# The order of TensorE's work within a step of a state-space layer: the gate projection moved from first place to behind the head products

**Profile.** One profiled execution on the slowest core, in us unless ns is written; L12 is line 12 of the kernel. 1 busy time (PEld: TensorE's weight loads), 2 busy tenths in 40 slices (PEclk: granted clock), 3 DMA queues, 4 the chain that ended last, 5 costly groups with the idle time before them and its releaser, 6 DMA issues. The chain is left out here.

```text
span 3737.5 us, 57730 instructions
## 1 busy us (share of the span) xinstructions
PE 3426.4 (92%) x18924; PEld 2853.2 (76%) x18924; DVE 2386.0 (64%) x3760; ACT 2026.4 (54%) x4236; POOL 774.4 (21%) x740
## 2 busy tenths in 40 slices
PE   4799999999999999999979999998489899999995
PEld 3588777777777787777867888887467678888884
DVE  5567556666565665666666777776766566666665
ACT  4466666666676666765654444443156444444441
POOL 3111120111211112111123333331211022222221
PEclk9899999999999999999989999999699899999998
DMA  2111100111010111011111100100100010100001
GB/s 65 53 37 42 37 21 26 37 42 37 27 31 26 43 37 32 26 31 37 37 64 31 46 29 30 40 29 4 49 1 0 17 42 29 46 30 29 29 12 43
DMA packets 112301, 123.93 MB, mean 33 GB/s; under 512 B 10261, under 2 KB 68010, under 8 KB 111994
## 3 DMA queue, kind: packets, MB, share of 16 engines
q1 hardware_dynamic: 111994, 120.04, 10.5%
HBM read 113.72 MB, written 6.29 MB: 32 GB/s over the span
## 5 line engine op out<-in xcount | busy, mean ns | idle before, releaser
L1536 POOL TENSOR_TENSOR mb_hid<-mb_hid,mb_skip_now 128x512 f32<-128x512 f32 x128 | 220.6, 1723 | 1473.9 <-DVE mb_hdt L1922 1473.9
L1904 DVE SCALAR_TENSOR_TENSOR mb_conv<-mb_padded,mb_conv_w,mb_conv 128x512 f32<-128x512 f32 x480 | 372.0, 776 | 167.6 <-ACT mb_conv L1760 140.8
L1650 PEld LDWEIGHTS mb_ps_w<-mb_hdt,mb_mix 128*128 128x128 f32 x2048 | 242.4, 194 | 68.6 <-issue 53.8
L210 PE MATMUL mb_ps_x<-mb_h_hi,mb_wx_hi 128*128 128x512 f32 x640 | 270.4, 422 | 23.4 <-DVE mb_wx_lo L1892 23.4
L1650 PE MATMUL mb_ps_w<-mb_hdt,mb_mix 128*128 128x64 f32 x2048 | 259.5, 281 | 24.3 <-DVE mb_mix L1966 24.3
L757 ACT ACTIVATE xa_probs<-xa_masked,xa_negmax 128x128 f32<-128x128 f32 x512 | 199.6, 391 | 115.7 <-DVE xa_negmax L878 115.7
L212 PE MATMUL mb_ps_x<-mb_h_hi,mb_wx_lo 128*128 128x512 f32 x640 | 258.6, 404 | 0.0
L211 PE MATMUL mb_ps_x<-mb_h_lo,mb_wx_hi 128*128 128x512 f32 x640 | 256.5, 401 | 0.0
L750 ACT ACTIVATE xa_o_hi<-xa_ps_o 128x512 fp32r<-128x512 f32 x128 | 76.6, 598 | 331.9 <-PE xa_ps_o L212 331.9
L1966 DVE TENSOR_TENSOR mb_mix<-mb_mix,mb_cb 128x1024 f32<-128x1024 f32 x128 | 170.4, 1331 | 103.0 <-ACT mb_mix L1791 100.6
L210 PE MATMUL mb_ps_x<-mb_wg_hi,mb_h_hi 128*128 128x512 f32 x512 | 218.4, 427 | 0.0
(11 more groups left out here) (368 smaller groups left out, 9264.7 us busy)
## 6 DMA issues: line engine op xcount, KB each, us to landing
mb_raw_x<-L_attn_in_proj_w SPq DMA_DIRECT2D x80, 256.0 KB, 2.9
mb_raw_g<-L_attn_in_proj_w SPq DMA_DIRECT2D x64, 256.0 KB, 2.8
mb_raw_o<-L_attn_out_proj_w SPq DMA_DIRECT2D x64, 256.0 KB, 3.6
xa_raw_a<-L_xattn_wq SPq DMA_DIRECT2D x8, 1024.0 KB
xa_raw_a<-L_xattn_wo SPq DMA_DIRECT2D x8, 1024.0 KB, 5.1
xa_raw_a<-L_xattn_Wq SPq DMA_DIRECT2D x8, 1024.0 KB
xa_raw_a<-L_xattn_Wo SPq DMA_DIRECT2D x8, 1024.0 KB, 5.3
mb_segment<-mb_sum_rows SPq DMA_DIRECT2D x256, 8.0 KB
```

The source lines that it names most:

```text
L210: nc.tensor.matmul(dst, a_hi, b_hi, start=first, stop=False)
L1536: nc.gpsimd.tensor_tensor(rows, rows, over(skip_now[:], 2, PH), ALU.mult).then_inc(s_skip, 1)
L1650: last = nc.tensor.matmul(ps_w[b % 2][:, cols], mix[b % 2][:, j, :], hdt[:, cols], start=True, stop=True)
L1904: nc.vector.scalar_tensor_tensor(out=conv[:, part, :], in0=padded[:, part, j:j + P], scalar=taps[j], in1=conv[:, part, :], op0=ALU.mult, o ...
```

**Old kernel.**

- time, median of 3 runs: 3734.77 us (3734.05 to 3735.48)
- profiled execution, its own time: 3739.28 us
- profiled execution, span: 3737.5 us
- TensorE products busy (PE): 3426.4 us, 92%
- weight loads of TensorE busy (PEld): 2853.2 us, 76%
- VectorE busy (DVE): 2386.0 us, 64%
- ScalarE busy (ACT): 2026.4 us, 54%
- GpSimd busy (POOL): 774.4 us, 21%
- mean granted clock of TensorE: 0.959

**Computes.**

```python
proj = jnp.einsum('bsd,od->bso', h, in_proj_w)
gate = proj[..., :D_INNER]                              # D_INNER = 128 heads x 64
hBC = jax.nn.silu(causal_conv(proj[..., D_INNER:D_INNER + CONV_DIM], conv_w, conv_b))
...
hid_dt = hid * dt[..., None]
L = jnp.exp(segsum(Ac))                                 # decay between two tokens, by head
M = jnp.einsum('bcihn,bcjhn->bcijh', Ch, Bh) * jnp.transpose(L, (0, 2, 3, 4, 1))
Y_diag = jnp.einsum('bcijh,bcjhp->bcihp', M, hc)
...
yg = y * jax.nn.silu(gate)
ygr = ygr * jax.lax.rsqrt(jnp.mean(ygr * ygr, axis=-1, keepdims=True) + EPS)
out = jnp.einsum('bsd,od->bso', ygr.reshape(b, s, D_INNER) * gnorm_w, out_proj_w)
```

**Modification.** In the loop over the steps the call that issues the gate of sequence b + 3 moves from the first place to the place between the head products of b and the output projection of b - 1. The orders of ScalarE, VectorE, GpSimd and the DMA queue stay as they were, and so do all waits.

```diff
--- before.py
+++ after.py
@@ -1694,13 +1694,13 @@
                         sum_steps()
                     decay_sums(g, hf, 0)
                     for b in range(B):
-                        if b + 3 < B:
-                            gates(g, hf, b + 3)
                         if b >= 1:
                             turn_gated(u * B + b - 1)
                         if b + 1 < B:
                             decay_sums(g, hf, b + 1)
                         heads(g, hf, b)
+                        if b + 3 < B:
+                            gates(g, hf, b + 3)
                         if b >= 1:
                             output(u * B + b - 1)
```

**Forecast.** The prediction took TensorE as the limit in the state-space layer and summed 3734.8 + 45.6 (gate) - 6 (late waits) + 7 (clock) = 3781 us, range 3764 to 3806.

**Outcome.** Run time went up by 2.0%.

The changed kernel takes 3810.01 us (median of 4 runs, 3808.07 to 3812.69) against 3735.12 us before: 2.0% slower, ratio 1.0203, 95% interval 1.019 to 1.0216. The profiled execution has a span of 3809.6 us, 72.1 us more than before.

The account below looks back on a forecast made before the run.

Parts of the forecast that it names:

- The gate's own time: Step 0 of each half-group: `heads` start no earlier and the gate's time is added behind them, 16 x 2.85 = 45.6 us.
- The later steps: Steps after step 0: the gate only trades places; the last gate's later place takes back other waits, -6 us.
- The clock: TensorE at step 0: 4.2 us idle may lower the clock, at one half-group in four 4 x 1.7 = 7 us.
- The forecast's own bound: TensorE's clock falling behind the new idle time in all half-groups, at 1.7 us each: 27 us.
- The strongest way to the other side: Late in half-groups: slack removes waits (21.2, 4 us) and low clock (27 us), giving 3728 us; chance of faster 0.03.

**Why the prediction was right in its direction and wrong in its size.**

The change made the kernel 75 us slower (3810.0 against 3735.1 us) because one gate of 2.8 us in each of the 16 half-groups no longer fills TensorE's wait ahead of the first `heads`. (Each half-group of 8 heads has a loop of 8 steps, from step 0 on, and `heads` are the 16 head products of a step.) That has two parts: the gate comes behind the wait and costs 45.0 us, and the longer idle time brings TensorE's clock down earlier and for longer, which costs a further 31.0 us (step 0 has 110.5 us at half clock over the 16 half-groups, and had 44.4). With this one gate moved and no other the kernel took 3810.1 us; with this one left ahead of step 0 and the others behind `heads` it took 3736.8 us, the same as before.

**The gate's own time: right.** The prediction said that `heads` of step 0 start no earlier, since Relu, Exp and mixing end when they did, and that the gate's 2.85 us are added behind it, 45.6 us in all. From the first decay sums to `heads` it is 5.66 us in both kernels, and the step with one gate more is 45.0 us longer over the 16 half-groups. With the wait filled by products whose result nobody reads, so that step 0 ran at full clock in both orders, the changed order took 3752.0 us and the order of before 3722.0 us: the step with one gate more was again 45.0 us longer, and steps 5 and 6 gave 12.5 us back, about half of it because the clock fell in step 6 of the other order.

**The later steps: right, with luck in the sum.** They were to lose nothing and to give back about 6 us late, 4 us from waits of `heads` and the rest from the wait for split weights. Steps 1 to 3 take 416.5 us against 416.1; steps 5 and 6 take 6.8 us less, as ScalarE has taken its last gate in time and its Relu of sequence 6 starts 0.11 us behind `heads` and not 0.76 us. The wait for split weights did not move (21.1 against 21.2 us), so all of the gain came from the first source, and the match with 6 us is in part luck. The prediction had read the 24.3 us of waits of `heads` as 16 of 1.27 us and 4 us of others; they are 15 in step 0, 18.9 us, and 14 of 0.38 us late in the loop, 5.3 us.

**The clock: the step that failed.** The prediction expected the new idle time to bring the clock down in one half-group of four, at 1.7 us each, and took 7 us for it. It is +31.0 us, which makes 24 of the 29 us between forecast and measured time: step 0 takes 145.1 us over the 16 half-groups, 114.1 before, and 93.8 with no fall of the clock. Two things were wrong. First, the fall was judged by another wait, of 3.46 us, followed by 3.5 us at 0.51; the trace of before held the same step itself, where the clock already fell in 12 of the 15 half-groups that wait ahead of `heads`, for 1.27 us in most, and took 20.3 us. Behind the new idle time, 4.20 us in two pieces, it was down in all 16. Second, the size: the clock is now at 0.50 from the start of `heads` and for some 6 us in a half-group read from the trace (`heads` 3.65 us, not 2.00, then half of the gate), where it was 3.2 us behind `heads`; a step 0 loses 51.3 / 16 = 3.2 us, and not 1.7. The forecast's own bound, all half-groups at 1.7 us, was 27 us, below what was measured.

That the idle time is the cause, and not the order of the products, was shown by filling it. With 12 products whose result nobody reads in place of the gate, the clock behaved nearly as in the kernel before (it fell in 10 half-groups, not 12), step 0 took 112.9 us and the kernel 3761.1 us; with 5 more ahead of `heads`, the clock stayed at 1.00 through step 0 in all half-groups, step 0 took 92.5 us and the kernel 3752.0 us, 58 us less than the changed kernel for more work. The Trainium skill says in "TensorE: Matmul & The Clock Gate", section "Why this matters for your kernels", to leave no long idle gaps of TensorE between bursts of products, since the clock drops back to half. This trace agrees with the direction, and by measurement short gaps were enough here: two of 1.21 and 2.99 us, and in most half-groups a single one of 1.27 us.

**The strongest way to the other side** was that waits vanish late in each half-group, and with them stretches at the low clock. Only 6.8 us came back; between the half-groups TensorE spent 27.3 us at the half clock, and 20.5 us before.

**What stays open.** The kernel with 12 products in the wait was 18 us faster than expected. Its step 0 took what was expected, and 13 us lie in stretches that were not changed, where the other profiles scatter by 3.5 and 7.3 us; for the half of it that lies between the half-groups the trace shows less time at half clock (10.2 us, and 27.3 in the changed kernel). Why a wait of 1.27 us brings the clock down in 12 half-groups and not in 3 was not settled. With the wait of the kernel before filled, the clock fell in step 6 of 4 half-groups, where the only idle time near is a wait of 0.38 us that 10 others have too; so idle time ahead of `heads` explains step 0, and not every fall.

**What to carry to other kernels.**

Before work is moved on the engine that sets the time, look at the step where the loop starts and the step where it ends: in the steady steps an order can be free, while the same instruction is the only thing that fills a wait at the start. Look up what the clock does behind each wait in the kernel as it is, before judging what a longer one will do. A wait that can't be shortened may be worth filling: here 5 products of 512 columns for nothing, put into the 1.27 us wait of each half-group of the kernel before, made it 0.35% faster (3722.0 us, ratio 0.9965, 0.9951 to 0.9979).

**What the runs showed of the hardware that was not expected.**

- The granted clock fell to 0.50 in 12 of 15 half-groups after a single idle stretch of 1.09 to 1.28 us between stretches without idle time; with it filled, step 0 ran at full clock in all 16.
- With idle stretches of 1.21 and 2.99 us, the clock was at 0.50 from the first product behind them; with 1.27 us, where it fell, it did so 0.4 to 2.2 us behind that product.
- A fall that is removed in one place may come in another: with step 0 at full clock in the kernel before, step 6 took 6.7 and not 5.2 us in 4 of 16 half-groups, behind a wait of 0.38 us.
